# The head of a data-dependent sampling layer: which bounds are loaded when, and in which order hats, masks and words are made

## What was changed

`group_range` no longer uses `value_load` but allocates a register for each bound, loads it, and snaps it with the same limits. That holds for every engine and every group. In the head of a layer ScalarE and SyncE load the four bounds of group 0 first, and those of groups 1 to 3 later: ScalarE after its hats, SyncE after it has issued the words' transfer. ScalarE makes the four y pairs first and then both x units. VectorE waits for the words, loads the first word, its list and the bounds of group 0 and makes the counts (new helper `group_counts`) before the masks instead of after them.

```diff
         def group_range(eng, g):
-            return [eng.value_load(ranges[0:1, 4 * g + i:4 * g + i + 1], min_val=lo, max_val=hi)
-                    for i, (lo, hi) in enumerate(lim)]
+            found = []
+            for i, (lo, hi) in enumerate(lim):
+                reg = eng.alloc_register(f"range{next(held)}")
+                eng.reg_load(reg, ranges[0:1, 4 * g + i:4 * g + i + 1])
+                found.append(eng.snap(reg, min_val=lo, max_val=hi))
+            return found
+        def group_counts(eng, g):
+            xlo, xhi, ylo, yhi = group_range(eng, g)
+            return turns(eng, xlo, xhi), spans(eng, ylo, yhi)
...
 # dcn_sync
-            group = [group_range(sp, g) for g in range(G)]
+            group = [group_range(sp, 0)]
             for b in range(2):
                 load_rows(b, 0, group[0][0] + 2 * b, group[0][2])
             sp.reg_add(regs["units"], regs["units"], 2)
             sp.wait_ge(d_cols, l + 1)
             sp.dma_start(words..., unit_words[0:MAX_PAIRS, :]).then_inc(d_words, 16)
+            group += [group_range(sp, g) for g in range(1, G)]
...
 # dcn_act
-            group = [group_range(act, g) for g in range(G)]
+            group = [group_range(act, 0)]
-            pair_hats(0, 0, group[0][0])
             for k in range(4):
                 row_hats(to, 0, group[0][2], 2 * k, 2, first_hats)
-            pair_hats(1, 0, group[0][0] + 2)
+            for b in range(2):
+                pair_hats(b, 0, group[0][0] + 2 * b)
+            group += [group_range(act, g) for g in range(1, G)]
             act.wait_ge(d_words, 16 * (l + 1))
...
 # dcn_dve: moved from behind the masks to ahead of them (with fetch_list's definition)
+            dve.wait_ge(d_words, 16 * (l + 1))
+            unit_word(dve, regs, 0, "word0")
+            fetch_list(0)
+            first_group = group_counts(dve, 0)
...
-            dve.wait_ge(d_words, 16 * (l + 1))
-            unit_word(dve, regs, 0, "word0")
-            fetch_list(0)
             for g in range(G):
-                xlo, xhi, ylo, yhi = group_range(dve, g)
-                m, nc_ = turns(dve, xlo, xhi), spans(dve, ylo, yhi)
+                m, nc_ = group_counts(dve, g) if g else first_group
```

More of the change, by code:

```diff
@@ L1400, in dcn_dve, with fetch_list @@
                                      op1=ALU.add).then_inc(d_cols, 1)
+            def fetch_list(b):
+                word = dve.snap(regs[f"word{b}"], min_val=0, max_val=(1 << 23) - 1)
+                dve.reg_load(regs[f"list{b}"], tap_lut[0:1, bass.ds(word & 511, 1)])
+                tap_pairs(dve, word, regs[f"pairs{b}"])
+            dve.wait_ge(d_words, 16 * (l + 1))
+            unit_word(dve, regs, 0, "word0")
+            fetch_list(0)
+            first_group = group_counts(dve, 0)
             masks = OM.rearrange("p j y -> p (j y)")[:, 2 * G * TAPS:2 * G * TAPS + TAPS]
@@ L1412, in dcn_dve @@
                 dve.wait_ge(pads_zero, 2)
[L1414 to L1418, removed]
             def take_next(b):
```

## The program it belongs to

```
value = (t @ Wv + bv)                        # N, H, W, G=4 groups, Cg=8 channels
om    = (t @ Wom + bom)                      # per pixel and group: 9 x offsets, 9 y offsets, 9 masks
loc_y = ys + ky + offset[..., 1];  loc_x = xs + kx + offset[..., 0]
out   = (bilinear(value, loc_y, loc_x) * mask).sum(over the 9 taps) @ Wo
```

## Where the time went without the edit

| what | us |
|---|---|
| median of 3 runs (lowest, highest) | 1226.09 (1226.06, 1228.05) |
| the profiled execution, own time | 1227.37 |
| its span | 1224.3 |
| TensorE busy | 1016.5 (83%) |
| VectorE busy | 906.2 (74%) |
| ScalarE busy | 398.9 (33%) |
| GpSimd busy | 156.2 (13%) |
| mean granted clock of TensorE | 0.917 |

### One profiled run, no edit

How to read it: one execution, slowest core, us unless ns; L and a number is a source line. 1 busy time by engine, 2 the same in 40 slices (tenths; PEclk the granted TensorE clock), 3 DMA queues, 4 the chain that set the end, 5 groups by cost and what they waited for, 6 DMA issues and landing times.

```text
span 1224.3 us, 25324 instructions
## 1 busy us (share of the span) xinstructions
PE 1016.5 (83%) x5436; PEld 388.7 (32%) x5437; DVE 906.2 (74%) x1633; ACT 398.9 (33%) x540; POOL 156.2 (13%) x131
## 2 busy tenths in 40 slices
PE   4997783499899989899852999989998999889974
PEld 3345662132232223233330322223222232222353
DVE  4656558388788868788774888768886888778862
ACT  4432321802412541411037304441435015520131
POOL 6000000001202221101100002111211011300100
PEclk9997876599999999999965999999999999989986
DMA  7800001101201220201111002320031012401201
GB/s 143 336 1 1 1 1 35 39 20 39 58 0 39 57 58 19 58 0 39 38 35 39 20 19 57 76 58 20 21 75 39 19 38 57 106 9 30 59 8 35
DMA packets 37587, 55.17 MB, mean 45 GB/s; under 512 B 16971, under 2 KB 18323, under 8 KB 37396
## 3 DMA queue, kind: packets, MB, share of 16 engines
q1 hardware_dynamic: 35268, 42.28, 14.7%
q0 software_dynamic: 2256, 12.17, 2.9%
HBM read 41.02 MB, written 13.39 MB: 44 GB/s over the span
## 4 chain that ended last, share of the span: by engine, by line
PE 64%; issue 11%; DVEq 9%; DVE 9%; ACT 4%; ACTq 1%; DMA 1%; POOL 0%; POOLq 0%
PE psA L1136 21%; PE T L1147 12%; PE psW L1147 12%; PE psA L736 6%; PE psA L1127 3%; DVE arena L1457 2%; DVEq L388 2%; DVE arena L1436 2%; DVE arena L1321 2%; PE psA L690 1%; DVEq L1457 1%; ACTq L417 1%; DVEq L1436 1%; ACT arena L1209 1%; DVEq L429 1%
## 5 line engine op out<-in xcount | busy, mean ns | idle before, releaser
L1436 DVE TENSOR_TENSOR arena<-arena 128x512 f32 x516 | 322.7, 686 | 128.3 <-issue 72.9
L1457 DVE TENSOR_TENSOR arena<-arena,psA 128x512 f32 x600 | 371.9, 681 | 38.8 <-issue 21.2
L1209 ACT ACTIVATE arena<-arena,cst 128x576 f32<-128x576 f32 (+2 forms) x236 | 167.1, 765 | 599.6 <-DVE arena L1436 544.4
L1136 PE MATMUL psA<-arena,cst 64*64 64x512 f32 x2064 | 332.2, 626 | 20.1 <-DVE arena L1436 19.7
L594 POOL TENSOR_TENSOR arena<-arena (+1 forms) x96 | 133.3, 1415 | 976.1 <-PEq L1140 976.1
L1147 PE MATMUL psW<-arena,cst 128*64 128x512 f32 x632 | 214.7, 618 | 2.1 <-DVE arena L1457 2.1
L1136 PEld LDWEIGHTS psA<-arena,cst 64*64 64x64 f32 x2064 | 119.2, 137 | 227.7 <-issue 223.7
L1147 PE MATMUL T<-arena,cst 128*64 128x512 f32 x568 | 187.4, 618 | 2.5 <-DVE arena L1457 1.9
L1214 ACT ACTIVATE arena<-arena 128x1152 f32<-128x1152 f32 (+1 forms) x94 | 132.4, 1409 | 6.1
L1127 PE MATMUL psA<-arena,cst 64*64 64x512 f32 x464 | 69.0, 667 | 72.8 <-issue 72.8
L1147 PEld LDWEIGHTS psW<-arena,cst 128*64 128x64 f32 x632 | 60.4, 134 | 154.9 <-DVE arena L1457 154.4
(11 more groups left out here) (215 smaller groups left out, 545.1 us busy)
## 6 DMA issues: line engine op xcount, KB each, us to landing
arena<-planes SPq DMA_DIRECT2D x124, 284.0 KB, 4.0
planes<-arena POOLq DMA_DIRECT2D x1, 10000.0 KB, 29.2
planes<-arena SPq DMA_DIRECT2D x4, 512.0 KB, 5.1
arena<-in_convw POOLq DMA_DIRECT2D x4, 472.0 KB, 8.8
X<-in_x SPq DMA_DIRECT2D x8, 128.0 KB, 10.7
out_x<-X SPq DMA_DIRECT2D x16, 64.0 KB, 1.8
cst<-in_consts SPq DMA_DIRECT2D x1, 528.0 KB, 4.8
arena<-in_w SPq DMA_DIRECT2D x8, 64.0 KB
```

What stands on the lines that cost most here:

```text
L1136: mm = pe.matmul(psA[64 * h:64 * h + 64, at:at + BANK], ident[rows, rows], Pt[rows, i, h], start=False, stop=True, skip_group_check=True, ...
L1209: act.activation(dst[:, i], src, ACT.Abs, bias=const("shift")[:, bass.ds(at + i, 1)]).then_inc(hat_abs, 1)
L1436: dve.tensor_tensor(Pt[:, i, h].rearrange("p (s y) -> p s y", s=SPAN), along_y, along_x.broadcast_to([128, SPAN, HW]), ALU.mult).then_inc( ...
L1457: dve.tensor_tensor(Mt[:, i, h].rearrange("p (y c) -> p y c", c=CG), v.rearrange("p (y c) -> p y c", c=CG), w.rearrange("p (y c) -> p y c" ...
```

## Measured

New time over old: 0.9831, so faster.

| | before | after |
|---|---|---|
| median, us (lowest, highest) | 1226.15 (1226.06, 1228.05), 4 runs | 1206.34 (1202.49, 1208.35), 4 runs |
| profiled execution, own time / span | 1227.37 / 1224.3 | 1207.62 / 1205.8 |

The ratio is 0.9831, 95% interval 0.9803 to 0.9859: faster by 1.7% where 1.8% was forecast. Five further runs of the same kernel (first experiment) gave 1202.62 and a ratio of 0.9795 (0.9781 to 0.9808).

A forecast was written before the change was run, and what follows sets the result against it. Bound: engines waiting on their own sequencers for register work, most in the layer heads. Heads 15.9, borders 4.5 and clock 2 make 22.4 us off: 1205.0 from the profiled execution, 1203.7 from the median, said as 1204; range 1196 to 1212.

The forecast's parts named there:

- price of a value on VectorE: Each bound loaded on VectorE: plain load and snap instead of value_load saves 0.22 us a value, bounds 0 and 0.29.
- words landed, after issue: Words transfer in the layer's head: lands 3.2 us after issue instead of 4.6, the rows having left before it.
- both heads: First product of each layer comes earlier: 8.0 us in layer one, 7.9 in layer two, 15.9 us together.
- VectorE's gaps at the six borders: Entries to groups 1 to 3: cheaper bound loads save 0.75 us each, 4.5 us in all, bounds 0 and 7.
- waits behind the borders (the clock): VectorE's waits for TensorE at low clock after borders: 2 us saved if low stretches are spared, bounds 0 and 9.6.
- slack of ScalarE's third x hats, layer two: Third x hats before their product in layer two: 10.8 us of slack, some 5 left after the change.
- Rival B: Words' transfer in each head: still lands 4.6 us after issue, the transfer itself being slow; 1206.5 to 1207, chance 0.12.
- Moving VectorE's loads ahead of the masks: VectorE in the head: its loads before the masks lose some 3 us of what ScalarE's order brings.
- Rival C: TensorE's clock stays up after most group borders: 7 us more gain than taken, 1197, chance 0.12.
- Rival A: Bound loads: the snap keeps the range test or costs the same, borders give 0; gain 14.1 us, 1212, chance 0.10.
- Rival D: Slower: low-clock stretches move into the accumulation, up to 0.44 us a step lost; 1238 at 80 us more, chance 0.03.
- Rival E: First spans: VectorE waits for ScalarE's later values what it gained; within 0.2% of before, 1224 to 1228, chance 0.03.

The follow-up runs named there:

- first experiment: The changed kernel run again with no edit, beside the kernel before, for the spread of its times and a second profile: 1202.62 us.

## Afterwards

### Why the prediction was right, step by step

| step | forecast | measured (first profile) |
|---|---|---|
| price of a value on VectorE | 0.41 us | 0.41 |
| first hat, from the columns (clears) | -6.0 | -6.1 |
| fourth y pair done | +4.4 | +4.5 |
| words landed, after issue | 3.2 (1.8 to 4.6) | 2.7 |
| first mask | +7.4 | +6.9 |
| four masks | 5.2, no gaps | 5.16, no gaps |
| first product | +14.6 | +14.05 |
| both heads | -15.9 | -17.3 |
| VectorE's gaps at the six borders | -4.5 | -7.1 |
| waits behind the borders (the clock) | -2 | +1.7 |
| the bodies away from the borders | 0 | -3.4 |
| both bodies | -6.5 | -8.8 |
| slack of ScalarE's third x hats, layer two | some 5 | 5.1 |

**The heads** went by the forecast chain. The 1.4 us more come from the words' landing, 0.5 a head, taken as the middle of two rows; the tail, 1.90 to 1.95, and the rest fit to a tenth. That the words were the place where the head would hang, and that the queue of rows had made them late, is shown by undoing SyncE's part. Rival B (late all the same) is out.

**Moving VectorE's loads ahead of the masks** was said to lose some 3 us of what the order brings; it lost 2.3 and 2.4 a head. It should have been weighed for what it says: the masks need nothing from the words, and stood behind a wait for them.

**ScalarE's order** was rightly on the chain of the kernel before, and rightly off it after: with VectorE at the words until 219 and loading until 223, hats that are done at 220.8 for a mask at 227.1 have 6 us to spare. The forecast said "the hats are all there" and did not draw the conclusion that the reordering bought nearly nothing. Undone, it costs 0.7 and 1.1.

**The bodies** gave 2.3 us more than forecast, but not by the forecast sum. VectorE's gap at the borders (3.50 to 3.63 now, where I had 3.6 to 4.0) fell from 4.42 to 3.50 at the first, 0.92 where I had 0.88, and so at the second; at the other four, as from 4.82, it fell by 1.3. At the one of these that I looked into, the first of layer two, a pause of about 0.4 us between two register moves of VectorE's queue, there before, is gone after. Its cause isn't known. Taken alone, the six gaps give 7.1 us where I had 4.5: 1.6 by these pauses, the rest because I let TensorE's 0.77 decide and rounded down. That TensorE restarts last is right (its old load alone costs 8.3), but its lateness is not added to VectorE's: it shows as a wait at the fifth product. The waits in the fifteen steps behind the borders grew meanwhile, so that the borders as a whole, waits and clock included, gave 5.4 us (112.0 to 106.5 in sum), less than the 6.5 forecast. The other 3.4 of the 8.8 came inside the groups, where no bound is loaded and I had forecast nothing. They hang on the form of the load all the same: with value_load on every engine 3.1 of them return, with value_load on TensorE alone none. What carries them isn't shown.

**The clock** was given 2 us and gave no such sum: VectorE's waits at the fifth products, where TensorE's low clock shows, came to 10.1 us before and 9.8 after. Rival C is true for one border: the first, where the gap on TensorE fell to 3.13 us, kept its full clock in both profiles of the changed kernel, and VectorE's wait there fell from 1.91 to 0.54. The window over it, after:
```profile
318.00:330.00 12.00, 8.42 (x49) 2.64 (x46) 7.55 (x13) 5.26 (x6) 0.00 (x0) 1.00 0.40 98
```
The second fell into a longer low stretch than before (6.8 us against 3.4; the window above lies in it), and the four others still have theirs. Over all profiles the clock fell at 18 of 18 borders where TensorE's gap was 4.0 to 4.1 us, at 36 of 48 where it was 3.1 to 3.2, and at 8 of 18 (two, five and one, in three kernels) where it was 0.5 to 0.6. So a shorter gap makes the fall rarer, and by how much at one kernel's borders no row let me forecast. By the Trainium skill, TensorE: Matmul & The Clock Gate, section "HAM oscillation — how this bites in real kernels", taking out the waits between bursts keeps the clock; these runs agree only in part, for even with the gap nearly gone it wasn't kept at every border.

**Rival A** is out by the MOVE. **Rival D** (slower, by the clock) is out by the time itself; TensorE's mean granted clock didn't fall (0.917 before, 0.92 after). **Rival E** is out for this kernel, by the 5.1 us of slack left: third x hats done at 666.34, product at 671.47. These two lines are ScalarE's and VectorE's, layer two:
```profile
665.18 1.16 ACT L1224 ACTIVATE arena<-arena 128x1152 f32<-128x1152 f32 x1
```
```profile
671.47 2.50 DVE L1452 TENSOR_TENSOR arena<-arena 128x512 f32 x4 [0.49 <-issue]
```

**The sum** was right for a weaker reason than it looks. The heads' part stands on its forecast chain; that the bodies came near theirs is in part luck, errors of 2.6, 3.7 and 3.4 us setting each other off. Heads and bodies gave 26.1 us in the first profile, against 22.4 forecast; its untouched parts happened to lie 7.6 us worse, and the first four runs with it (1206.3), so that the number hit. The second profile has the same heads and bodies, untouched parts near those of before, and 1202.6 as its runs' median, 1.4 us under the forecast.

### What to carry to other kernels

Price register work by the queue's own instructions: changing the bounds-checked load (0.53 to 0.63 us, taken four times at each entry to a group) gave 21.9 us alone where the reordering gave 14.1, and it counts on every engine that restarts. When several waits end close together, place each load by what it waits for: work that needs nothing from a transfer goes ahead of the wait, loads run on the sequencer beside vector instructions already issued, and a load that nobody needs yet holds back everything behind it. And cut the profile at fixed instructions before comparing: the heads repeated to 0.1 us in profiles whose totals lay 7 us apart.

### What the runs showed of the hardware that was not expected

- TensorE's clock can fall where TensorE is busy: in the first profile after, the window 129 to 134 us is at 0.54 with TensorE busy all 5.00 us, in the next profile of the same kernel at 1.00. It cost about 3.5 us there. Both levels appear in the same instructions, so a total carries this scatter.
- How long TensorE idles at a border doesn't by itself say whether its clock falls: with 3.1 to 3.2 us idle it fell at 36 of 48 borders, with 0.5 to 0.6 at 8 of 18, with 4.0 to 4.1 at all 18. At one and the same border with 3.14 us idle VectorE's wait was 0.54 to 0.56 us where the clock stayed up and 1.5 to 2.3 where it fell; with 4.01 us idle and a fall it was 3.17 in one kernel, 1.4 and 1.9 in two others.
- The words' transfer of 17.5 KB landed 4.6 us after its issue right behind four row loads and 2.7 us with these out of the way. The Trainium skill, DMA: Bandwidth & Descriptors, section "Anatomy of one DMA", has about 2.0 us as the fixed cost on GpSimd's path; this one, issued by SyncE, lay 0.7 above it.
